# The start of an attention and mixture-of-experts kernel rearranged: packed tables, split loads, keys before queries, spreading by block

## What was changed

- The tables that are used in bf16 come from memory as bf16, two to a 32-bit word, and are no longer made on VectorE (six instructions less). The loads of the first sequence and of the tables are split in two; the key weights are loaded ahead of the query weights.
- The reorderings of the two biases go from VectorE to ScalarE, which already had those of the weights; the value weights are loaded where they are used, without a copy.
- TensorE begins with 9 products of zeros, 128x512 in bf16, then takes the keys, the turning of keys and scores, and the ranking of the first candidates ahead of the queries. The queries go through bank_o rather than bank_m.
- The first two query blocks are spread one at a time: the second one in the turns i = 1 and 2. The zeroing of the twelve later blocks of qbd_hl is dealt out anew: 2 by VectorE and 5 by GpSimd at the start, and the last 5 by GpSimd after its maxmask of turn 0.
- The weighing of the first rows' probabilities (`weigh`) goes from GpSimd to VectorE.

```diff
-        ident_bf = sb("ident_bf", [P, P], BF16)
-        negid_bf = sb("negid_bf", [P, P], BF16)
-        seen_bf = sb("seen_bf", [P, P], BF16)
-        future_bf = sb("future_bf", [P, P], BF16)
-        minus_same_bf = sb("minus_same_bf", [P, P], BF16)
...
+        ident_bf, negid_bf, seen_bf = tables["ident_bf"], tables["negid_bf"], tables["seen_bf"]
+        future_bf, minus_same_bf, mask0 = tables["future_bf"], tables["minus_same_bf"], tables["mask0"]
+        still = sb("still", [P, 512], BF16)
...
         FIRST = 2
...
-        ZEROING = 3
+        ZEROED_BY_DVE = 2
...
+        N_WARM = 9
...
         @block.sync
         def _(sp):
-            sp.dma_start(xt_sb[:, 0, :], x_t[0]).then_inc(xt_in[0], 16)
-            sp.dma_start(wkvs_in_sb[:], w_kvs).then_inc(wkvs_in, 16)
-            sp.dma_start(table[:], consts).then_inc(table_in, 16)
+            sp.dma_start(xt_sb[:, 0, 0:P], x_t[0][:, 0:P]).then_inc(xt_first_in, 16)
+            sp.dma_start(table[:, 0:N_FIRST], consts[:, 0:N_FIRST]).then_inc(first_table_in, 16)
+            sp.dma_start(xt_sb[:, 0, P:T], x_t[0][:, P:T]).then_inc(xt_in[0], 16)
+            sp.dma_start(table[:, N_FIRST:], consts[:, N_FIRST:]).then_inc(table_in, 16)
             sp.dma_start(xt_sb[:, 1, :], x_t[1]).then_inc(xt_in[1], 16)
             for s in range(SEQS):
...
-            sp.wait_ge(qbd_zeroed, ZEROING)
+            sp.wait_ge(bf_zeroed, 1)
             for s in range(SEQS):
...
                                  q_bf[slot_rows(h), s, FIRST * QB:T].rearrange("p (k q) -> p k q", q=QB)
                                  ).then_inc(spread_bf_in[s], 16)
                 sp.wait_ge(q_lo_done, s + 1)
+                sp.wait_ge(hl_zeroed[s], 2 if s == 0 else 3)
                 for h in range(SLOTS):
...
+            pool.memset(qbd_hl[:, 0, FIRST + ZEROED_BY_DVE:NBLK].bitcast(F32), 0.0).then_inc(hl_zeroed[0], 1)
             pool.memset(vals[:], 0.0).then_inc(vals_zeroed, 1)
-            pool.memset(qbd_hl[:, 0, FIRST:NBLK].bitcast(F32), 0.0).then_inc(qbd_zeroed, 1)
-            pool.memset(qbd_hl[:, 1, FIRST:NBLK - 3].bitcast(F32), 0.0).then_inc(qbd_zeroed, 1)
+            pool.memset(qbd_hl[:, 1, FIRST:FIRST + 1].bitcast(F32), 0.0).then_inc(hl_zeroed[1], 1)
...
             pool.wait_ge(vals_zeroed, 1)
-            def spread_lo(s):
-                shape = [P, FIRST, SLOTS, QB]
+            def spread_lo(s, k):
+                shape = [P, SLOTS, QB]
+                pool.wait_ge(q_lo_done, s + 1)
                 pool.tensor_tensor(
-                    qbd_hl[:, s, 0:FIRST, 1], q_hl[:, s, 0:FIRST, 1].unsqueeze(2).to_broadcast(shape),
-                    tables["head"].unsqueeze(1).unsqueeze(3).to_broadcast(shape), ALU.mult).then_inc(qlo_ready, 1)
+                    qbd_hl[:, s, k, 1], q_hl[:, s, k, 1].unsqueeze(1).to_broadcast(shape),
+                    tables["head"].unsqueeze(2).to_broadcast(shape), ALU.mult).then_inc(qlo_ready, 1)
...
-            def weigh(i):
-                pool.wait_ge(exp_done, HALVES * i + 2)
-                e = probs[0:QB, i % 2]
-                pool.tensor_tensor(e, e, tables["times"][0:QB, :].unsqueeze(1).to_broadcast([QB, HEADS, QB]),
-                                   ALU.mult).then_inc(weighted, 1)
...
             pool.wait_ge(table_in, 16)
-            def begin(s):
-                pool.wait_ge(q_lo_done, s + 1)
-                spread_lo(s)
-                spread_values(s, 1)
-            begin(0)
             for i in range(TURNS + 2):
                 s, k = turn_of(i)
                 if i < TURNS and k + 1 < NCAND:
                     chosen(s, k + 1)
-                if i == 1:
-                    begin(1)
+                if i == 0:
+                    spread_values(0, 1)
+                    spread_lo(0, 0)
                 if 1 <= i and turn_of(i - 1)[1] + 2 <= NCAND:
                     spread_values(turn_of(i - 1)[0], turn_of(i - 1)[1] + 2)
-                if i in (1, 2):
-                    weigh(i - 1)
                 if i < TURNS:
                     max_less_mask(i)
+                if i == 0:
+                    for b in (slice(FIRST + 1, FIRST + 3), slice(FIRST + 3, NBLK)):
+                        pool.memset(qbd_hl[:, 1, b].bitcast(F32), 0.0).then_inc(hl_zeroed[1], 1)
+                    spread_values(1, 1)
+                    spread_lo(1, 0)
+                if i in (1, 2):
+                    spread_lo(i - 1, 1)
...
             def turn_bq():
                 pe.wait_ge(bq_row_ready, 2)
-                mm(bank_o[:, 0:1], bq_row[:], ones_row[:]).then_inc(bq_done, 1)
+                mm(bank_b[0][:, 0:1], bq_row[:], ones_row[:]).then_inc(bq_done, 1)
             def queries(s):
                 pe.wait_ge(xt_in[s], 16)
-                use_bank_m(q_lo_done, s + 1)
-                mm(bank_m[:], wq_sb[:], xt_sb[:, s, :]).then_inc(q_done, 1)
+                wait(pe, q_lo_done, s)
+                mm(bank_o[:], wq_sb[:], xt_sb[:, s, :]).then_inc(q_done, 1)
             def project(s, c):
                 if c == 1:
-                    pe.wait_ge(xt_in[s], 16)
+                    pe.wait_ge(xt_in[s] if s else xt_first_in, 16)
...
                     return
...
                 s, k = turn_of(i)
...
                 if k < FIRST:
-                    pe.wait_ge(qbf_ready, s + 1)
+                    pe.wait_ge(qbf_ready, SEQS * k + s + 1)
                 else:
...
+            pe.wait_ge(still_zeroed, 1)
+            for _ in range(N_WARM):
+                mm(bank_a[0][:], still[:, 0:P], still[:])
+            pe.wait_ge(wkvs_in, 16)
+            pe.wait_ge(wkvs_ready, 1)
+            project(0, 1)
+            pe.wait_ge(first_table_in, 16)
+            turn(0, 1)
             turn_bq()
             pe.wait_ge(wq_ready, 1)
             queries(0)
-            pe.wait_ge(wkvs_ready, 2)
-            for s in range(SEQS):
-                project(s, 1)
             pe.wait_ge(table_in, 16)
-            turn(0, 1)
-            pe.wait_ge(tables_ready, 1)
+            count(0, 1)
+            project(1, 1)
             for i in range(TURNS + 2):
                 s, k = turn_of(i)
                 s1, k1 = turn_of(i - 1)
...
                     turn(s1, k1 + 2)
                 if i < TURNS:
                     logits_a(i)
-                if i == 0:
-                    queries(1)
...
-                if i < TURNS and k < NCAND:
+                if 0 < i < TURNS and k < NCAND:
                     count(s, k + 1)
                 if 1 <= i <= TURNS:
                     logits_b(i - 1)
...
+                if i < TURNS and k + 2 <= NCAND:
+                    project(s, k + 2)
                 if i == 0:
                     turn(1, 1)
-                if i < TURNS and k + 2 <= NCAND:
-                    project(s, k + 2)
+                    queries(1)
...
         @block.scalar
         def _(act):
-            act.dma_start(bq_in_row[:], bq.rearrange("c o -> o c")).then_inc(bq_in, 16)
-            act.dma_start(wq_in_sb[:], wq_t).then_inc(wq_in, 16)
+            act.dma_start(wk_in_sb[:], w_kvs[:, 0:C]).then_inc(wk_in, 16)
+            act.dma_start(wkvs_sb[:, C:KVS], w_kvs[:, C:KVS]).then_inc(wkvs_in, 16)
             act.dma_start(bias_k_in[:], b_kvs[:, 0:C].to_broadcast([P, C])).then_inc(bias_in, 16)
             act.dma_start(bias_all[:, C:KVS], b_kvs[:, C:KVS].to_broadcast([P, KVS - C])).then_inc(bias_in, 16)
+            act.dma_start(wq_in_sb[:], wq_t).then_inc(wq_in, 16)
+            act.dma_start(bq_in_row[:], bq.rearrange("c o -> o c")).then_inc(bq_in, 16)
...
             act.wait_ge(half_set, 3)
             act.activation(warm[:], eps[:], ACT.Exp)
+            act.wait_ge(wk_in, 16)
+            act.activation(in_rows(wkvs_sb[:, 0:C]), by_head_dim(wk_in_sb[:]), ACT.Copy).then_inc(wkvs_ready, 1)
+            act.wait_ge(bias_in, 32)
+            act.activation(in_rows(bias_all[:, 0:C]), by_head_dim(bias_k_in[:]), ACT.Copy).then_inc(bias_ready, 1)
+            act.wait_ge(bq_in, 16)
+            act.activation(in_rows(bq_row[:]), by_head_dim(bq_in_row[:]), ACT.Copy).then_inc(bq_row_ready, 1)
             act.wait_ge(wq_in, 16)
             act.activation(in_rows(wq_sb[:]), by_head_dim(wq_in_sb[:]), ACT.Copy).then_inc(wq_ready, 1)
-            act.wait_ge(wkvs_in, 16)
-            act.activation(in_rows(wkvs_sb[:, 0:C]), by_head_dim(wkvs_in_sb[:, 0:C]), ACT.Copy).then_inc(wkvs_ready, 1)
-            act.activation(wkvs_sb[:, C:KVS], wkvs_in_sb[:, C:KVS], ACT.Copy).then_inc(wkvs_ready, 1)
-            act.wait_ge(bq_ready, 1)
             def queries(s):
                 act.wait_ge(q_done, s + 1)
-                act.activation(q_bf[:, s], bank_m[:], ACT.Identity, bias=bq_sb[:])
-                act.activation(q_hl[:, s, :, 0, :], bank_m[:].rearrange("p (k q) -> p k q", q=QB), ACT.Identity,
+                act.wait_ge(bq_ready, 1)
+                act.activation(q_bf[:, s], bank_o[:], ACT.Identity, bias=bq_sb[:])
```

(134 more changed lines are left out.)

## The program it belongs to

```python
# x: (16, 512, 128); 16 heads of 8; each query sees the 64 best-scored keys among those before it
q, k, v = x @ Wq.T + bq, x @ Wk.T + bk, x @ Wv.T + bv          # then split in heads
key_scores = x @ Wks + bks
masked = where(causal, key_scores[:, None, :], -inf)
_, top_k_idx = top_k(masked, 64)
top_k_idx = minimum(top_k_idx, pos)       # the first 64 rows take their own key several times
logits = q . k[top_k_idx] / sqrt(8);  probs = softmax(logits);  out = probs . v[top_k_idx]
x = layernorm(x + out @ Wo.T + bo)
# then 8 experts of 128x128, top 2 by softmax of x @ gate_w.T, and one shared expert
h = silu(xe @ w1[e]) * (xe @ w3[e]);  x = layernorm(x + shared + sum of h @ w2[e])
```

## The kernel as it stood

| what | value |
|---|---|
| median of 3 runs | 182.52 us (182.35 to 183.02) |
| profiled execution, its own time | 182.04 us |
| its span, slowest core | 179.6 us (cores: 175.6 to 179.6) |
| mean granted clock of TensorE, that core | 0.937 |
| busy | TensorE 74%, VectorE 75%, GpSimd 53%, ScalarE 33% |
| chain that ended last, by engine | VectorE 37%, TensorE 32%, DMA 12%, GpSimd 8%, issue 5%, ScalarE 3% |
| chain, first 23 us | almost all VectorE and TensorE |
| chain, 23.7 to 32.6 us | GpSimd (spreading, values, weighing, maxmask) with 1.8 us of issue |

### Profiler output for the unedited kernel

How to read it: one execution, slowest core, us unless ns; L and a number is a source line. 1 busy time by engine, 2 the same in 40 slices (tenths; PEclk the granted TensorE clock), 3 DMA queues, 4 the chain that set the end, 5 groups by cost and what they waited for, 6 DMA issues and landing times.

```text
span 179.6 us, 3552 instructions; the slowest of 8 cores (175.6 to 179.6 us)
## 1 busy us (share of the span) xinstructions
PE 133.2 (74%) x1326; PEld 92.6 (52%) x1326; DVE 134.0 (75%) x292; ACT 60.2 (33%) x131; POOL 95.9 (53%) x105
## 2 busy tenths in 40 slices
PE   0287387879989999963959995497957919797920
PEld 0233143545656666632646773486745817686820
DVE  6899955277898888897566754998585539899752
ACT  3232114334435555541233252035405134353200
POOL 8947467898955588785244362083700053962011
PEclk9999999999999999996696999969999987999985
DMA  5641313195000000000000770000000970002002
GB/s 151 148 136 20 78 28 71 40 216 183 2 5 0 4 0 4 5 0 0 0 4 4 207 258 5 4 0 0 0 0 9 218 244 2 4 0 58 2 0 58
DMA packets 9762, 9.73 MB, mean 54 GB/s; under 512 B 5633, under 2 KB 8450, under 8 KB 9490
## 3 DMA queue, kind: packets, MB, share of 16 engines
q1 hardware_dynamic: 9168, 9.25, 19.1%
q10 hardware_dynamic: 578, 0.26, 0.8%
HBM read 7.97 MB, written 0.56 MB: 47 GB/s over the span
## 4 chain that ended last, share of the span: by engine, by line
DVE 37%; PE 32%; DMA 12%; POOL 8%; issue 5%; ACT 3%; POOLq 1%; DVEq 0%; SPq 0%; ACTq 0%
PE bank_kv L485 8%; PE bank_b L485 8%; DMA gate_b<-gate_dram 7%; PE bank_o L485 6%; PE bank_a L485 4%; DMA qbd_bf<-gate_dram 4%; DVE probs L1014 3%; DVE x L945 3%; PE bank_m L485 3%; DVE probs L1011 3%; DVE q_hl L1004 3%; POOL xe L435 2%; DVE stats L932 2%; DVE rden L914 2%; DVE qbd_hl L860 2%
## 5 line engine op out<-in xcount | busy, mean ns | idle before, releaser
L400 POOL TENSOR_TENSOR maxmask<-rowmax,mask 128x512 bf16<-128x512 f32 x32 | 32.5, 1036 | 22.7 <-PE bank_b L485 11.1
L485 PE MATMUL bank_kv<-w_sb,probs 128*128 128x128 f32 x144 | 20.4, 285 | 8.1 <-DVE probs L1014 8.1
L485 PEld LDWEIGHTS bank_kv<-w_sb,probs 128*128 128x128 f32 x144 | 18.9, 197 | 12.2 <-DVE probs L1014 11.1
L753 ACT ACTIVATE probs<-bank_b 128x512 f32<-128x512 f32 x32 | 17.6, 594 | 19.2 <-PE bank_b L485 19.2
L435 POOL TENSOR_TENSOR xe<-xt_sb,qbd_bf 128x512 f32<-128x512 f32 x8 | 10.7, 1347 | 19.0 <-DMA qbd_bf<-gate_dram 17.0
L908 DVE TENSOR_REDUCE rowmax<-bank_a 128x4 f32<-128x512 f32 x32 | 20.5, 681 | 0.1
L1004 DVE TENSOR_TENSOR q_hl<-xe,q_hl 128x512 fp32r<-128x512 f32 x15 | 12.3, 819 | 9.2 <-ACT q_hl L785 9.2
L914 DVE RECIPROCAL rden<-bank_o 128x128 f32<-128x128 f32 x16 | 15.2, 950 | 3.6 <-PE bank_o L485 3.6
L485 PE MATMUL bank_a<-q_hl,w_hi 128*128 128x512 f32 x36 | 13.8, 469 | 3.6 <-DVE q_hl L1004 3.6
L785 ACT ACTIVATE q_hl<-xe 128x512 fp32r<-128x512 f32 x16 | 10.1, 630 | 16.6 <-POOL xe L435 15.1
L435 POOL TENSOR_TENSOR xe<-xt_sb,gate_b 128x512 f32<-128x512 f32 x8 | 10.2, 1280 | 6.9 <-DMA gate_b<-gate_dram 3.5
(11 more groups left out here) (119 smaller groups left out, 314.0 us busy)
## 6 DMA issues: line engine op xcount, KB each, us to landing
gate_b<-gate_dram SPq DMA_DIRECT2D x1, 1536.0 KB, 11.9
qbd_bf<-gate_dram SPq DMA_DIRECT2D x1, 1536.0 KB, 10.7
gate_b<-in_w SPq DMA_DIRECT2D x2, 576.0 KB, 7.0
qbd_hl<-q_hl SPq DMA_DIRECT2D x16, 48.0 KB, 1.9
w_sb<-in_w SPq DMA_DIRECT2D x1, 576.0 KB, 9.1
xt_sb<-in_x_t SPq DMA_DIRECT2D x2, 256.0 KB, 5.5
xn_sb<-in_x SPq DMA_DIRECT2D x2, 256.0 KB, 9.6
gate_b<-gate_dram SPq DMA_DIRECT2D x1, 512.0 KB, 6.0
```

The source lines that it names most:

```text
L400: pool.tensor_tensor(maxmask[:, i % 2, g], rowmax[:, i % 2, g].unsqueeze(2).to_broadcast([P, PAIRS, P]), mask_of(s, k).unsqueeze(1).to_bro ...
L485: return pe.matmul(out_, lhs, rhs, start=start, stop=stop, skip_group_check=True)
L753: act.activation(probs[:, i % 2, SLOTS * g:SLOTS * (g + 1)].rearrange("p h q -> p (h q)"), bank_b[g][:], ACT.Exp, scale=SCALE).then_inc(ex ...
```

## On the chip

Slower: a run takes 2.4% more time than it did.

The changed kernel takes 186.39 us (median of 4 runs, 185.29 to 187.41) against 182.44 us (median of 4, 181.13 to 183.02): ratio 1.024, 95% interval 1.015 to 1.0331. It is slower, by more than the noise, and outside the range of 175.0 to 180.5 us that was given. Some executions of a kernel fall into a slower state; all ratios are taken over the others alone, so they can differ slightly from the quotient of two medians. The profiled execution took 187.41 us; its slowest core is core 0, with a span of 185.5 us (the eight cores: 178.9 to 185.5).

A forecast was written before the change was run, and what follows sets the result against it. First turns bound by VectorE to about 23 us, GpSimd to about 38, TensorE from about 40 (4.7 us a turn). Gain 48.3 - 43.3 = 5 us, less half a microsecond for the clock: 182.5 - 4.5 = 178.0 us, range 175.0 to 180.5.

The forecast's parts named there:

- the failed step: At the start: VectorE's bias copy (3.24 us) and six table copies go; ranks near 8 us, first spread near 10.5 to 11.
- 5 us of gain: VectorE's product with the output weights begins at 43.3 instead of 48.3 us; all later stages simply shift.
- the second failed step: GpSimd loses the 2.35 us weighing; its maxmask, 30.60 before, comes near 23, turns up to the fourth 6 to 7 us earlier.
- The weights' arrival: After SyncE's spreads the weights take 9.1 us, landing about 43.5; the output-weights product begins near 42.5 to 43.5, not 41.5.
- the slow case: Zero products and denser start lower the clock before 76 us, four turns run slower: about 185 us; chance of slower 0.05.
- half a microsecond: Taken off the gain for a clock drop that comes sooner because TensorE is busier.

## Looking back

### Why the prediction was wrong

**The start: the failed step.** The prediction had the ranks of the first keys near 8 us and the first spread of the queries near 10.5 to 11 us instead of 11.69, and built its 5 us of gain on that. It took the order of the engines' lists and not the arrival of what they wait for. The main cause of the slowdown is the order "keys ahead of queries": the keys need their bias, which comes in two loads, and the later of them, issued at 2.13 us, is the last that the start waits for. It is used at 9.83 to 12.29 us, depending on the core, so the ranks came at 12.04 to 14.50 us and could not come near 8. ScalarE has that bias ahead of the query weights in its list, and TensorE has the turning of the keys ahead of the query product, so all query work stands behind a DMA that it doesn't need. The first spread leaves at 15.44 to 17.90 us, and turn 0 starts 3.2 us later than before.

Two comparisons show it. With the loads put back alone the ratio to the kernel before stayed at 1.019 (1.0121 to 1.0259); with the same loads and the queries ahead of the keys the spread left at 8.4 to 8.8 us and the ratio was 1.0016 (0.9971 to 1.006). And in the changed kernel the spread follows the use of the bias by 5.60 or 5.61 us on all eight cores. The order alone, with the loads as changed, was not tried. There the query weights land late too (10.0 us after an issue at 2.6 us, core 0), so it might have brought less; but they were not what the spread waited for, as their reordering came 0.66 us after the bias on core 0 and 1.43 us on core 6 and the distance of the spread was the same.

The trace of before held the warning, on one core. Its VectorE on core 1:

```profile
11.31 0.22 DVE L856 TENSOR_SCALAR mask<-table 128x128 bf16<-128x128 f32 x1
13.72 0.28 DVE L1017 COPY bias_all<-bias_k_in 128x128 f32<-128x128 f32 x1 [2.19 <-DMA bias_all<-in_b_kvs]
```

On core 3, which the page shows, the same copy began at 10.80 right after other work, and the landing of the bias was hidden: issued at 2.12 us and landed 8.3 us later, it was there at 10.4. So the removal of VectorE's 3.24 us copy and six table copies could bring the keys forward by some 0.4 us on this core (an estimate from these two numbers) and by nothing on core 1.

Of such loads the Trainium skill says ("DMA: Bandwidth & Descriptors", section "Issuing engines are not separate DMA queues") that DMAs issued from ScalarE, SyncE or GpSimd run on the same 16 engines and interleave. The trace agrees as far as it goes: ScalarE's 64.5 KB took 10.1 us beside SyncE's 293 KB of tables, which took 9.4 us, and with the other loads back in their old queues and order the bias, fourth in ScalarE's queue both times, came no earlier (used at 9.82 to 13.49 us).

**GpSimd relieved, VectorE loaded: the second failed step.** The prediction put GpSimd's second maxmask near 23 us and the turns up to the fourth 6 to 7 us earlier. It counted what left GpSimd and not what VectorE took over. The maxmask came at 27.51 to 29.96 us over the cores, and from turn 1 to turn 3 the changed kernel takes 16.6 us against 11.5 (means over the cores). Only the way to turn 1 became shorter, 6.2 us from turn 0 instead of 10.0, and the weighing has no part in that, as it comes later. Timeline of core 7 of the changed kernel, which shows the next turn:

```profile
21.24 4.40 POOL L467 MEMSET qbd_hl<- 128x2048 f32 x2
...
22.43 0.68 DVE L872 TENSOR_TENSOR qbd_hl<-q_hl,table 128x512 fp32r<-128x512 f32 x1
...
27.51 2.03 POOL L418 TENSOR_TENSOR maxmask<-rowmax,table 128x512 bf16<-128x512 f32 x2
28.52 0.43 DVE L905 TENSOR_TENSOR kvs<-bank_kv,bias_new 128x257 f32<-128x257 f32 x1 [3.36 <-PE bank_kv L496]
28.86 1.23 DVE L872 TENSOR_TENSOR qbd_bf<-q_bf,table 128x512 bf16<-128x512 bf16 x1
...
29.50 1.49 POOL L399 TENSOR_TENSOR qbd_hl<-q_hl,table 128x512 fp32r<-128x512 f32 x1
...
30.02 1.52 DVE L872 TENSOR_TENSOR qbd_hl<-q_hl,table 128x512 fp32r<-128x512 f32 x1
...
31.46 1.21 DVE L1035 TENSOR_TENSOR probs<-probs,table 64x1024 f32<-64x1024 f32 x1
32.60 0.33 DVE L912 SCALAR_TENSOR_TENSOR ties<-bank_kv,kvs,table 128x128 f32<-128x128 f32 x1
...
33.38 0.29 PE L496 MATMUL bank_kv<-beats,table 128*128 128x128 bf16 x1 [2.20 <-DVE beats L916]
...
33.71 1.22 PE L496 MATMUL bank_b<-qbd_hl,kt_hi 64*128 64x512 f32 x4
...
35.29 1.04 PE L496 MATMUL bank_b<-table,maxmask 128*128 128x128 bf16 x8
...
37.77 0.68 DVE L872 TENSOR_TENSOR qbd_bf<-q_bf,table 128x512 bf16<-128x512 bf16 x1
38.37 0.69 DVE L872 TENSOR_TENSOR qbd_hl<-q_hl,table 128x512 fp32r<-128x512 f32 x1
```

Two spreads and the weighing stand between the candidates (28.52) and the ranks (32.60), and TensorE's exact logits stand behind the count of those ranks. The maxmask from GpSimd was finished at 29.54 and was taken up only at 35.29: on this core GpSimd was relieved, and nothing waited for it any more. With the middle put back (both first blocks of a sequence spread at once, the weighing on GpSimd) the stretch fell to 13.4 us and the ratio was 1.0118 (1.0079 to 1.0157), an interval that just overlaps that of the changed kernel; with that and the start put back the ratio was 0.9982 (0.993 to 1.0035). So the share of this part in the time is smaller than that of the start, and it shows more clearly in the turns than in the ratios.

The spreads take 1.23 and 1.52 us here beside GpSimd's work, and 0.68 and 0.69 us a turn later. The Trainium skill has a rule for this ("SBUF — State Buffer", section "SBUF: two separate sides"): VectorE, where it has two SBUF inputs, and a GpSimd operation that reads SBUF share a port pair as an exclusive lock, and the one that comes second waits. The durations agree with it, and beside GpSimd's zeroing, which reads nothing, a spread took 0.68 us (22.43); no run here isolated it.

**The weights' arrival: never reached.** The prediction limited the gain by the landing of the weights near 43.5 us. Its sum took the last spread DMAs as ended at 26.80 + 5.85 us, a row that counts seven of the eight; in the kernel before, the last load of weights was issued at 35.38 and landed 9.1 us later, at 44.5, 3.8 us before VectorE's product with the output weights began at 48.32, right behind other work. In the changed kernel that product began at 54.72 us and waited for no DMA either.

**The clock: not the cause; that the slow case hit the time was luck.** The prediction's slow case, about 185 us, had the zero products and a denser start bring a lower granted clock. The time came near it for another reason. The prediction let the clock fall only near 76 us before the change (the first lower slice of the page that it read, core 3, begins at 80.8 us), and took off half a microsecond for an earlier fall; no row shows that half microsecond. Without the zeros the ratio was still 1.0159 (1.0098 to 1.0221), and turn 1 to turn 3 took 16.9 us. The granted clock of core 7 was 0.50 from 25 to 35 us where it had been 1.00 before, that is the 1.2 GHz level. But the kernel before has the low level there too, on four of its eight cores. Core 0, busy time of the engines from 20 to 25 us:

```profile
20.00:25.00 5.00, 2.91 (x20) 1.08 (x18) 4.16 (x9) 0.78 (x4) 1.50 (x3) 0.50 0.30 57
```

The third number from the end is the granted clock. Its cores 0, 2, 4 and 6 were at 0.50 from 20 to 25 us, the others at 1.00, and turn 1 to turn 3 took 11.47 to 11.54 us on all eight. With the middle put back (both blocks spread at once, the weighing on GpSimd), the one core that kept 1.00 took 13.89 us, the others, at a mean of 0.56 to 0.77, took 12.94 to 14.07. So the lower clock did not make this stretch long in any row here; TensorE was waiting for VectorE (2.20 us ahead of the count at 33.38).

**What became of the gain.** With the start put back (the loads and the queries ahead of the keys, as before), turn 1 comes 3.2 us earlier than before (20.76, was 23.96), and by turn 3 it is 1.05 us behind, given back to the list of VectorE. With the middle put back as well, turn 1 comes 1.5 us earlier and turn 3 at the time of before (35.54, was 35.44), with turn 1 to turn 2 at 7.5 us against 5.7. On core 7 of this kernel:

```profile
24.63 0.29 PE L502 MATMUL bank_kv<-beats,table 128*128 128x128 bf16 x1 [1.51 <-DVE beats L919]
...
24.96 1.22 PE L502 MATMUL bank_b<-qbd_hl,kt_hi 64*128 64x512 f32 x4
```

Turn 1's first logits start as soon as the first spread is there, but the count of the ranks (from `beats`, the comparison of the candidates' scores) still stands behind the rest of VectorE's list: TensorE idles 1.41 to 1.84 us for it on each of the eight cores, before on none, and the exact logits begin at 24.96 us on this core, as in the kernel before (24.90). So the early start of turn 1 is no gain there. GpSimd's zeroing of 4.4 us in turn 0, which no run took away, is not what TensorE waits for there: none of its waits in this turn is put down to GpSimd.

### What to carry to other kernels

Before work is put first in an engine's list, look up on every core when its last input lands, not when it is issued: behind a late load, everything that follows in that list is late as well, even if its own inputs are there. Here that order was worth the whole loss of 2%. Before the removal of work is counted as a gain, look what ends next: here the removed work hid a wait that ended only 0.4 us before it. A wait that hides behind other work in the slowest core's trace may show on another core. When work goes from a loaded engine to one that is less busy on average, look where it lands between two steps that a third engine waits for.

### What the runs showed of the hardware

Loads of 64.5 KB at the start, fourth in ScalarE's queue, landed 7.7 to 10.1 us after their issue in the changed kernel, with the cores of one execution 2.5 us apart, while a 64 KB load that was second in that queue, issued 0.9 us earlier (query weights, loads as before), was there after 2.9 to 3.8 us.

Nine products of zeros from 1.18 us on left no difference in the time that could be measured: 1.0159 without them, 1.024 with them, with overlapping intervals. With loads and order of the start put back, the query product follows right behind the zeros and took 1.12 us at 5.44 (core 7), against 2.08 us at 8.15 in the kernel before (core 3), at a granted clock of 1.00 both times; no run took the zeros away there. Nor does the granted clock alone tell how long a product takes in the turns: four products of bank_b took 1.22 us at a granted clock of 0.50 (core 7 of the changed kernel, 33.71), but also at 1.00 in the kernel before (core 3, 24.89), and 0.73 us there five us later.
